# Expert results scattered straight to the output by token number, node loads on two queues, a bias row in two rounded parts

## The edit

The rows of z grow from 512 to 1,028 columns: z, two numbers (the token's number and its place among the probabilities; less 4096, so that a cleared row reads as "gone"), and the residual x. Each expert item gathers these, gathers its probabilities, computes y times probability plus x, and scatters the rows to the output by token number; rows that are gone fall outside the bound. The table of y, the way back to token order and the ten stores of the output go. In `node_output` base and x are loaded by ScalarE's queue, x in five buffers instead of all ten tiles at once; the memory for x in all tiles goes. In `edges` the bias row of the parts is split in two float32r rows, and the exponentials come after six copied parts instead of eight; the table is cleared in two transfers per block instead of one.

```diff
+TOKEN_IDS = 4
+TOKEN_X = D + TOKEN_IDS
+TOKEN_W = TOKEN_X + D
+GONE = 4096
...
@@ edges, SyncE
-                rows = dram.tokens[bass.ds((2 * i + s) * TOKEN_BLOCK, TOKEN_BLOCK), :].rearrange("(p r) d -> p r d", r=2)
-                sp.dma_start(rows, clear[0:TOKEN_BLOCK // 2, :].unsqueeze(1).to_broadcast([TOKEN_BLOCK // 2, 2, D]))\
-                  .then_inc(tokens_cleared, 16)
+                for part in (slice(0, TOKEN_X), slice(TOKEN_X, TOKEN_W)):
+                    rows = dram.tokens[bass.ds((2 * i + s) * TOKEN_BLOCK, TOKEN_BLOCK), part].rearrange("(p r) d -> p r d", r=2)
+                    of = clear[0:TOKEN_BLOCK // 2, 0:part.stop - part.start]
+                    sp.dma_start(rows, of.unsqueeze(1).to_broadcast([TOKEN_BLOCK // 2, 2, part.stop - part.start]))\
+                      .then_inc(tokens_cleared, 16)
...
@@ edges, between the halves, ScalarE
+                act.wait_ge(late.centred, 1)
+                act.activation(b1_hi, late.b1[0:1, :], ACT.Copy).then_inc(b1_hi_ready, 1)
...
-                for n in range(8):
+                for n in range(6):
                     take_part(n)
                 for half in range(2):
...
-                for n in range(8, T):
+                for n in range(6, T):
                     take_part(n)
@@ edges, between the halves, VectorE
+                dve.wait_ge(b1_hi_ready, 1)
+                dve.tensor_tensor(b1_lo, late.b1[0:1, :], b1_hi.bitcast(F32), ALU.subtract).then_inc(b1_lo_ready, 1)
@@ edges, TensorE
-                pe.matmul(to, one[:, :], late.b1[0:1, :], start=True, stop=False)
+                pe.matmul(to, one[:, :], b1_hi, start=True, stop=False)
+                pe.matmul(to, one[:, :], b1_lo, start=False, stop=False)
...
@@ node_output
-        z = [m.sb(f"z{b}", [P, D]) for b in range(Z_SLOTS)]
+        x = [m.sb(f"x{b}", [R, D]) for b in range(X_SLOTS)]
+        z = [m.sb(f"z{b}", [P, TOKEN_W]) for b in range(Z_SLOTS)]
...
             for n in range(T):
                 load_sums(n)
-                load_base(n)
-                load_residual(n)
                 if n >= SUM_SLOTS:
                     load_expert(n - SUM_SLOTS)
...
+            sp.wait_ge(prob_ready, 1)
+            sp.dma_start(dram.prob.rearrange("(p n) a -> p (n a)", n=T), prob[:, :]).then_inc(prob_stored, 16)
...
+            for n in range(IN_SLOTS + 1):
+                load_base(n)
+                load_x(n)
             for k in ROUNDS:
                 in_turn(copy_normT, k)
                 in_turn(make_z, k - 1)
                 in_turn(squares, k + 1)
+                if k + 5 > IN_SLOTS:
+                    in_turn(load_base, k + 5)
+                if k + 4 > IN_SLOTS:
+                    in_turn(load_x, k + 4)
...
@@ experts, GpSimd
+            def gather_prob(i):
+                pool.wait_ge(rows_ready, 2 * (i + 1))
+                pool.indirect_dma_start(out=prob[:, i:i + 1], out_offset=None, in_=dram.prob,
+                                        in_offset=bass.IndirectOffsetOnAxis(ap=prob_at[:, i:i + 1], axis=0))\
+                    .then_inc(prob_in[i % OUT_SLOTS], 16)
+            def store_rows(i):
+                pool.wait_ge(added, i + 1)
+                pool.indirect_dma_start(out=out, out_offset=bass.IndirectOffsetOnAxis(ap=number_i[:, i:i + 1], axis=0),
+                                        in_=y[i % OUT_SLOTS][:, :], in_offset=None, bounds_check=NODES - 1, oob_is_err=False)\
+                    .then_inc(stored[i % OUT_SLOTS], 16)
+            for i in range(AHEAD):
+                gather_z(i)
+            gather_prob(0)
             for i in range(ITEMS):
...
+                in_turn(gather_prob, i + 1)
+                in_turn(gather_z, i + AHEAD)
+                in_turn(store_rows, i - 1)
+            store_rows(ITEMS - 1)
@@ experts, VectorE
             for i in range(ITEMS):
                 following = add_first_bias(i + 1) if i + 1 < ITEMS else None
+                in_turn(rows, i + 2)
                 add_second_bias(i, e)
+                add_residual(i)
                 e = following
-            for t in range(T):
-                dve.wait_ge(y_in[t % Y_SLOTS], 16 * (t // Y_SLOTS + 1))
-                dve.scalar_tensor_tensor(out=keep.x[:, t, :], in0=taken[t % Y_SLOTS][0:R, :], scalar=keep.prob[0:R, t:t + 1],
-                                         in1=keep.x[:, t, :], op0=ALU.mult, op1=ALU.add).then_inc(added, 1)
```

More of the change, by code:

```diff
@@ L71 @@
 ITEMS = (NODES - EXPERTS) // P + EXPERTS
+TOKEN_IDS = 4
+TOKEN_X = D + TOKEN_IDS
+TOKEN_W = TOKEN_X + D
+GONE = 4096
 assert NODE_TILES * NODE_ROWS == NODES and EDGE_TILES * EDGE_ROWS == EDGES and SUPERS * SUPER == EDGE_TILES
-assert SUM_ROWS >= NODES + P
+assert SUM_ROWS >= NODES + P and GONE > NODES
 class Chain:
@@ L853, in edges @@
         expo_split = [m.sb(f"expo_split{s}", [P, SUPER, 2 * HEADS], F32R) for s in range(2)]
-        weighted = [m.sb(f"weighted{b}", [P, D]) for b in range(2)]
+        clear = m.sb("clear", [P, TOKEN_X])
+        weighted = [m.sb("weighted", [P, D]), clear[:, 0:D]]
         weighted_hi = [wide_r[:, b, 0:D] for b in range(2)]
@@ L857, in edges @@
         sum_out = wide
-        product, clear = weighted
+        product = weighted[0]
         h_part, hT = query
@@ L881, in edges @@
         rank_of = [m.sb(f"rank_of{s}", [P, SUPER]) for s in range(2)]
-        one = m.sb("one", [1, R])
+        one = m.sb("one", [1, R], F32R)
+        b1_hi, b1_lo = keep.w1e_hi["k"][0:1, :], keep.w1e_lo["k"][0:1, :]
         pF = [m.ps(f"pF{b}") for b in range(2)]
@@ L952, in edges @@
         one_ready = m.sem("one_ready")
+        b1_hi_ready = m.sem("b1_hi_ready")
+        b1_lo_ready = m.sem("b1_lo_ready")
         bias_v_ready = m.sem("bias_v_ready")
@@ L1213, in constants @@
                 pool.memset(clear[:, :], 0.0).then_inc(clear_ready, 1)
-                pool.memset(one[:, :], 1.0).then_inc(one_ready, 1)
+                pool.memset(one[:, :].bitcast(F32), 1.0).then_inc(one_ready, 1)
             rolled(pool, step, between)
@@ L1706, in between @@
             def between():
+                part_of_value_bias()
                 pe.wait_ge(one_ready, 1)
-                part_of_value_bias()
+                pe.wait_ge(b1_hi_ready, 1)
+                pe.wait_ge(b1_lo_ready, 1)
                 for n in range(2):
@@ L1752, in node_output @@
         SUM_SLOTS = 5
+        X_SLOTS = 5
         w1, w2, ws, bs, g_col, be_col = late.w1, late.w2, late.ws, late.bs, late.g_col, late.be_col
@@ L1772, in node_output @@
         mv = m.sb("mv", [R, 2])
-        z = [m.sb(f"z{b}", [P, D]) for b in range(Z_SLOTS)]
+        x = [m.sb(f"x{b}", [R, D]) for b in range(X_SLOTS)]
+        z = [m.sb(f"z{b}", [P, TOKEN_W]) for b in range(Z_SLOTS)]
+        with_x = [of[0:R, TOKEN_X:TOKEN_W] for of in z]
+        ids_i = m.sb("ids_i", [R, 2, T], I32)
+        ids = m.sb("ids", [R, 2, T])
+        prob = m.sb("prob", [R, T])
         zT = m.sb("zT", [P, KC, P])
@@ L1812, in node_output @@
         limit = m.sb("limit", [P, ITEMS])
-        first_row = m.sb("first_row", [P, ITEMS])
+        last_row = m.sb("last_row", [P, EXPERTS])
         way = m.sb("way", [P, ITEMS])
         to_region = m.sb("to_region", [P, ITEMS])
-        back = m.sb("back", [P, T, EXPERTS])
-        back_row = m.sb("back_row", [P, T])
         pA = m.ps("pA")
@@ L1834, in node_output @@
         base_ready = m.sem("base_ready")
-        x_in = [m.sem(f"x_in{n}") for n in range(T)]
+        x_in = [m.sem(f"x_in{b}") for b in range(X_SLOTS)]
         x_scaled = m.sem("x_scaled")
@@ L1855, in node_output @@
         z_ready = m.sem("z_ready")
+        z_named = m.sem("z_named")
+        ids_ready = m.sem("ids_ready")
+        prob_ready = m.sem("prob_ready")
+        prob_stored = m.sem("prob_stored")
         z_turned = m.sem("z_turned")
@@ L1920, in add_second_bias @@
                 pool.wait_ge(x_scaled, n + 1)
-                pool.tensor_tensor(keep.x[:, n, :], keep.x[:, n, :], late.b2[0:R, :], ALU.add).then_inc(residual_ready, 1)
+                pool.tensor_tensor(x[n % X_SLOTS][:, :], x[n % X_SLOTS][:, :], late.b2[0:R, :], ALU.add).then_inc(residual_ready, 1)
             def attention(n):
@@ L1948, in _ @@
             pool.iota(pad_i[:, :], [[P - R, NODE_TILES]], base=TOKEN_PADS + 1 - R, channel_multiplier=1).then_inc(order_ready, 1)
+            pool.iota(ids_i[:, 0, :], [[R, T]], base=-GONE, channel_multiplier=1).then_inc(ids_ready, 1)
+            pool.iota(ids_i[:, 1, :], [[1, T]], base=-GONE, channel_multiplier=T).then_inc(ids_ready, 1)
             for k in ROUNDS:
@@ L1995, in residuals @@
             def residuals(n):
-                to = keep.x[:, n, :]
+                to = with_x[n % Z_SLOTS]
+                if n == 0:
+                    dve.wait_ge(z_cleared, Z_SLOTS)
+                if n >= Z_SLOTS:
+                    dve.wait_ge(z_stored[n % Z_SLOTS], 16 * (n // Z_SLOTS))
                 dve.wait_ge(second_done, n + 1)
                 dve.wait_ge(residual_ready, n + 1)
```

(92 more changed lines are left out.)

27 lines of the change are left out of this document (6 added, 21 removed).

## The computation

```python
h = layernorm(x)
kv = concat([h[src], edge_attr])                    # 20000 x 640
k, v = mlp_k(kv), mlp_v(kv)                         # 20000 x 512, 16 heads
q = mlp_q(h)
logits = sum(q[dst] * k, -1) / sqrt(32)
alpha = segment_softmax(logits, dst)                # maximum and sum per destination
att = segment_sum(alpha[..., None] * v, dst)        # 1250 x 512
x = x + mlp_out(concat([att, h])) + h

z = layernorm(x)
probs = softmax(z @ Ws + bs); e = argmax(probs)     # one expert of 8 for each token
y = gelu(z @ W1[e] + b1[e]) @ W2[e] + b2[e]
return x + y * max(probs)
```

## Baseline

| | |
|---|---|
| time, median of 3 runs | 2068.68 us (2067.05 to 2073.85) |
| the profiled execution's own time | 2074.64 us |
| its span, mean granted TensorE clock | 2072.9 us, 0.944 |
| busy: PE, DVE, ACT, POOL | 1855.1, 1413.4, 1160.6, 1187.8 us |
| node stage, first load issued to last scatter issued | 1788.9 to 1942.2 us |
| loads in it, 1800 to 1820 us: DMA share, rate | 0.33, 126 GB/s |
| expert stage, first gather issued | 1952.3 us |
| one item of it on TensorE | about 4.27 us |
| last DVE instruction ends | 2059.2 us |

### Profiler output for the unedited kernel

How to read it: one execution, slowest core, us unless ns; L and a number is a source line. 1 busy time by engine, 2 the same in 40 slices (tenths; PEclk the granted TensorE clock), 3 DMA queues, 4 the chain that set the end, 5 groups by cost and what they waited for, 6 DMA issues and landing times. The chain is left out here.

```text
span 2072.9 us, 35941 instructions
## 1 busy us (share of the span) xinstructions
PE 1855.1 (89%) x8866; PEld 1431.9 (69%) x8866; DVE 1413.4 (68%) x3401; ACT 1160.6 (56%) x2232; POOL 1187.8 (57%) x1058
## 2 busy tenths in 40 slices
PE   3799949999999999997999999999999999379492
PEld 2567638888888888884488888888878887145361
DVE  6744338888888888887577787777877776267422
ACT  5323236666666666683276766676767675144220
POOL 0000046777777777774168878888887885343121
PEclk9888879999999999998999999999999999689796
DMA  6113367665666655665367777777777778444133
GB/s 176 45 57 104 101 159 228 194 183 172 179 185 193 185 172 176 181 183 167 106 123 147 149 135 144 152 152 139 140 148 151 138 139 211 94 146 155 56 118 121
DMA packets 210051, 306.10 MB, mean 148 GB/s; under 512 B 60284, under 2 KB 117852, under 8 KB 209600
## 3 DMA queue, kind: packets, MB, share of 16 engines
q0 software_dynamic: 74640, 184.42, 38.3%
q1 hardware_dynamic: 129728, 116.00, 19.9%
q10 hardware_dynamic: 5616, 4.89, 0.8%
HBM read 217.83 MB, written 86.89 MB: 147 GB/s over the span
## 5 line engine op out<-in xcount | busy, mean ns | idle before, releaser
L1670 PE MATMUL edges_pL<-edges_w_hi,edges_hid_hi 128*128 128x512 f32 x1280 | 529.6, 414 | 5.0 <-DVE edges_hid_lo L1411 5.0
L1672 PE MATMUL edges_pL<-edges_w_hi,edges_hid_lo 128*128 128x512 f32 x1280 | 508.6, 397 | 0.0
L1671 PE MATMUL edges_pL<-edges_w_lo,edges_hid_hi 128*128 128x512 f32 x1280 | 507.7, 397 | 0.0
L1135 POOL DMA_INDIRECT edges_table<-first_layer_k,edges_src_at x160 | 158.9, 993 | 333.6 <-DMA edges_src_at<-keep_src_i 274.2
L1169 POOL DMA_INDIRECT sums<-edges_wide,edges_out_at x160 | 272.2, 1701 | 78.8 <-issue 29.5
L1672 PEld LDWEIGHTS edges_pL<-edges_w_hi,edges_hid_lo 128*128 128x128 f32 x1280 | 242.1, 189 | 58.0
L1670 PEld LDWEIGHTS edges_pL<-edges_w_hi,edges_hid_hi 128*128 128x128 f32 x1280 | 242.0, 189 | 54.6 <-DVE edges_hid_lo L1411 6.2
L1671 PEld LDWEIGHTS edges_pL<-edges_w_lo,edges_hid_hi 128*128 128x128 f32 x1280 | 243.4, 190 | 47.7
L1411 DVE TENSOR_TENSOR edges_hid_lo<-edges_hid,edges_hid_hi 128x1024 fp32r<-128x1024 f32 x160 | 196.1, 1226 | 81.0 <-ACT edges_hid_hi L1261 80.6
L1382 DVE TENSOR_TENSOR edges_first<-edges_pF,edges_table 128x512 f32<-128x512 f32 x320 | 218.8, 684 | 42.9 <-PE edges_pF L1642 21.1
L1231 ACT ACTIVATE edges_square<-edges_first 128x512 bf16<-128x512 f32 x320 | 200.1, 625 | 54.6 <-DVE edges_first L1382 53.5
(11 more groups left out here) (398 smaller groups left out, 3476.6 us busy)
## 6 DMA issues: line engine op xcount, KB each, us to landing
edges_drow<-dst_rows SPq DMA_DIRECT2D x80, 256.0 KB, 6.4
keep_ef<-in_edge_attr SPq DMA_DIRECT2D x80, 250.0 KB
tokens<-edges_weighted SPq DMA_DIRECT2D x40, 260.0 KB
sums<-prep_zero SPq DMA_DIRECT2D x2, 2992.0 KB, 13.1
outp_sums<-sums SPq DMA_DIRECT2D x20, 265.6 KB
expert_out<-ffn_y SPq DMA_DIRECT2D x17, 256.0 KB
late_room<-in_L_ffn_W SPq DMA_DIRECT2D x8, 512.0 KB, 11.8
tokens_w<-in_L_ffn_W SPq DMA_DIRECT2D x8, 512.0 KB, 13.9
```

The source lines that it names most:

```text
L1135: pool.indirect_dma_start(out=table[s][:, t, :], out_offset=None, in_=dram.table["kv".index(net)], in_offset=bass.IndirectOffsetOnAxis(ap= ...
L1670: pe.matmul(pL[t % 2][:, :], hi, w2_hi[:, c, :], start=(c == 0), stop=False)
L1671: pe.matmul(pL[t % 2][:, :], hi, w2_lo[:, c, :], start=False, stop=False)
L1672: mm = pe.matmul(pL[t % 2][:, :], lo, w2_hi[:, c, :], start=False, stop=(c == KC - 1))
```

## Measured

Run time went down by 1.2%.

The changed kernel takes 2042.84 us (median of four runs, 2042.58 to 2048.54) against 2068.69 us before (four runs, 2067.05 to 2073.85). The ratio is 0.9877, 95% interval 0.9853 to 0.9902: 25.9 us faster. The forecast was 2031 us with a range of 2012 to 2047 us; the gain is 11 us smaller than its sum.

What follows compares the result with a forecast made beforehand. The prediction took three places to bound the end in turn: the way after the last y, the node stage's loads, and the bias between the edge halves. 22 + 11 + 4 = 37 us off 2068.7 gave 2031 us, range 2012 to 2047.

Steps and rivals of the forecast that it cites:

- The tail: After the last y: one multiply-add and one scatter replace store, gather back, join and store; 22 us less.
- The node stage: Node stage loads: base and x on ScalarE's queue beside the old one; 11 us less in all.
- the loads set the pace, all from one queue: Node stage, tiles 2 to 7: loads explain rounds of 12.3 us against 9.6; 9.9 expected with a second queue.
- Its start, expected 2 us shorter: Start of the node stage: 2 us less with base and x on ScalarE's queue.
- the five rounds, expected 12 us shorter: Node stage, tile 2 to tile 7: 9.9 us a round instead of 12.3, 12 us less in all.
- the 3 us charged for ScalarE's issues and the wider rows: Node stage: 3 us of cost set against the 12 and 2 us expected from the second load queue.
- Between the halves: Between the edge halves: two rounded bias rows cost half the float32 row, 7 x 0.57 = 4 us less.
- The expert loop: Expert loop: GpSimd's three indirect transfers take 3.7 us an item, under TensorE's 4.27; nothing charged.
- the feared fall behind of 2.5 us an item: Rival, expert loop: shared queue lags TensorE, 17 x 2.5 = 42 us, load queues give nothing; near 2080 us; slower 0.03.
- the sum of 37 us: Whole kernel: 22 (end) + 11 (node stage) + 4 (between the edge halves) = 37 us less.

## Afterwards

### Why the prediction was right in direction and 11 us too hopeful

The change makes the kernel faster because the way from the last expert result to the end of the launch fell from 38.2 to 10.2 us: 28.0 us less, where the profiled spans differ by 26.1 and all other stretches together add 1.9. With the experts' part of the change alone, and the old loads and the old bias, the kernel took 0.9852 [0.9835, 0.9868] of the time before, against 0.9877 [0.9853, 0.9902] with everything: nothing of the gain needs the other parts.

**The tail: right mechanism, old end mis-sized.** The prediction took 22 us, from an end "near 2062" to one near 2040. That a multiply-add and one scatter's issue replace the round trip is what the trace shows. The step that failed put the old end just behind the last store's issue at 2060.3 us, though the measured span of 2072.9 us was at hand. The old stores went on moving at 128 GB/s and a DMA share of 0.33 until about 2069, and the span ended at 2072.9. Splitting only those ten stores in 112 and 13 rows, in the kernel before, took 10.9 us off its tail, so the drain was a cost of its own, and the change removed it too. The new end was taken too early as well: the span lasts 7.6 us after the last scatter's issue ends at 2039.23, not 3, and no rows land in that time, since the last three scatters move none (from 2030 to 2041 us the DMA moves 0 GB/s). What fills the 7.6 us no run shows; the tail is 10.2 to 10.3 us in all six profiles with the new experts. The two errors partly cancel: the old tail was taken 10.9 us too short, the new one 5.2, and so the term came out only 6 us too small, which is luck.

**The node stage: the step that failed.** The prediction read rounds of 12.3 us against 9.6 in the last two as "the loads set the pace, all from one queue", and expected -11 us from a second queue; the stage became 4.0 us longer (163.35 to 167.32 us, 169.59 in a second run). Its start, expected 2 us shorter, took 4.0 more, and the five rounds, expected 12 us shorter, took 2.1 more; the 3 us charged for ScalarE's issues and the wider rows were not measured by themselves. Two things were wrong:

- A queue was not the limit. Before, one queue moved 109 GB/s in the first 13 us of loading; after, two moved 111 together. With the transfers split in 112 and 13 rows the same two queues moved 264, and SyncE's queue alone 1.83 MB of it, where as the only queue it had moved 1.42. The limit was the form of the 125-row transfer, which kept 0.30 of the 16 engines busy, against 0.96 split. The Trainium skill, "DMA: Bandwidth & Descriptors", section "Issuing engines are not separate DMA queues", says that transfers run on the same 16 engines whoever issues them; the trace agrees with 109 and 111 GB/s. Worse, the second queue took half of that rate for base and x of four tiles at once, and so the first sums came 4.0 us later. With these loads back on one queue, tile by tile, tile 0's first sum came at 25.76 us instead of 30.30.
- The loads did not pace the middle rounds. With the split loads, where GpSimd's additions wait for a load at the first tile alone, the rounds from tile 2 to 7 took 13.0 us on average, no less than the 12.7 of the change. With most of GpSimd's two additions left out, at the old load rate, they took 11.2. There, VectorE's operations on one column took 0.16 us, beside the full additions 1.06 and 1.19 us. So "all loads in" is not what makes the last two rounds short. Of the 3 us between middle and last rounds the additions account for 1.5. The cause of the rest is open: the last rounds also lack the later tiles' denominators and attention, and TensorE's granted clock was 1.00 in them against 0.92 in the middle ones; neither was tried by itself, nor were split loads and narrow additions together.

**Between the halves: right mechanism, term too large.** Predicted 4 us, measured 2.8 (2.4 to 2.8 over all runs that have it). Two rounded rows take 0.65 us where the float32 row took 1.04: 0.39 us saved, not 0.57 (which is also more than the half of 1.05 that it was meant to be), and seven parts make 2.7. The earlier exponentials did let their gathers start sooner, at 1019.30 instead of 1024.74 us, but the first scatter of the value half is issued at 1039.45 as this line of the timeline of after shows, 1039.36 before; that part of the change bought nothing:

```profile
1039.45 2.06 POOL L1179 DMA_INDIRECT sums<-edges_wide,edges_out_at  x1 [10.41 <-ACT edges_wide L1294]
```

**The expert loop: right in its steady part, wrong at its start.** It was charged nothing, since three transfers an item should stay under TensorE's 4.27 us. The timeline of after in the steady loop agrees:

```profile
2001.58 1.01 POOL L2350 DMA_INDIRECT out<-ffn_y,ffn_number_i  x1 [0.73 <-issue]
...
2002.90 0.98 POOL L2344 DMA_INDIRECT ffn_prob<-prob,ffn_prob_at  x1 [0.30 <-issue]
...
2004.18 0.94 POOL L2338 DMA_INDIRECT ffn_z<-tokens,tokens_item_i  x1 [0.30 <-issue]
```

The gathers start at 1999.90 and 2004.18 us, 4.28 apart, with 0.73 us idle ahead of the scatter, so the feared fall behind of 2.5 us an item did not come. (By the prediction's own terms that would have ended at 2068.7 - 22 - 4 + 42 = 2085 us, not near 2080.) The loop lost 1.9 us once, at its start, where the second item's twice as wide rows land later; TensorE's timeline of after:

```profile
1956.66 1.09 PE L2448 MATMUL ffn_pZ<-keep_ident,ffn_z 128*128 128x128 f32 x4 [15.14 <-DMA ffn_z<-tokens,tokens_item_i]
1959.15 1.11 PE L2448 MATMUL ffn_pZ<-keep_ident,ffn_z 128*128 128x128 f32 x4 [1.41 <-DMA ffn_z<-tokens,tokens_item_i]
1960.12 2.99 PE L2456 MATMUL ffn_pH<-late_room,ffn_zT 128*128 x8
```

Before, one stretch of eight transposes ran from 1956.03 us, and the first layer began at 1957.92. 1.9 us is the least of six profiles with the new experts; the others lost 2.2 to 4.5 us. TensorE's clock goes with it. TensorE had stood idle for 15 to 16 us before the first item; from 8 to 16 us after the first gather its granted clock was 1.00 (2.4 GHz) in the kernel before, 0.88 in this profile, and 0.50 (1.2 GHz) in the second run of the changed kernel, where eight products of the first layer took 3.78 us (2.89 before) and the items 86.88 us in all. That the wider rows are what delays the clock was not tried by itself.

What the sum of 37 us became: tail 28 for 22, node stage -4 for 11, parts 2.8 for 4, the loop's start -1.9 for 0, that is 24.9; the remaining 1.2 are the two stretches (-4.0 and +2.9) that vary from run to run without the change. The node stage alone missed by 15 us; that the total missed by only 11 is luck in part, as the tail gave 6 us more than forecast.

### What to carry to other kernels

Here a DMA share that sat flat at a third, at a steady rate, came from the row count of the transfers (0.30 with 125 rows, 0.96 with 112 and 13): where a profile shows such a share, try another row count before another queue, and before adding a queue ask whose data the added traffic will delay. Take the end of a kernel from its span, not from the last store's issue. When the last rounds of a pipeline are faster than the middle ones, list all that they lack, the interleaved work of later tiles too, before calling it loads.

### What the runs showed of the hardware that was not expected

A scatter all of whose rows fall outside the bound moves nothing but is issued at full price. The windows view of after over the last items:

```profile
2030.00:2041.00 11.00, 5.20 (x17) 2.52 (x15) 4.05 (x6) 0.80 (x2) 3.02 (x3) 0.99 0.01 0
```

Three scatters of 128 rows are issued in it, at about 1.0 us of GpSimd each, and the DMA moves 0 GB/s: so the last three of the 17 items hold no token.

VectorE operations on one to eight columns, 0.16 us long with no GpSimd operation beside them, took 0.82 to 1.19 us beside GpSimd operations of 1.3 to 1.4 us; the three that this befell at one place of the changed kernel's chain took 3.07 us together, 2.6 more than they would alone.
